# The down projection of a gated MLP in seven block products per pair of token tiles, on eight Trainium2 cores

### Which function is being tuned?

```python
x = layernorm(x + wavelet_attention(x))          # D = 1024
# feed-forward part, HIDDEN = 3072, int8 weights scaled by 1/127
gate = x @ w_gate.T / 127
up   = x @ w_up.T / 127
h    = silu(gate) * up                           # 16384 x 3072
y    = layernorm(x + h @ w_down.T / 127)         # the down stage is h @ w_down.T
```

### What was edited?

The down stage works on pairs of token tiles. For a pair, the 2 x 2 blocks of h (two tiles by two halves of 12 hidden chunks) times the 2 x 2 blocks of the down weights (two halves of the chunks by two halves of the columns) are formed from seven products of 12 matmuls. Two products take h blocks and two weight blocks that VectorE has overwritten with sums, three take sums kept in tiles of their own (`hs`, `tf`). ScalarE copies banks to `yb` and to another bank, VectorE adds and subtracts these copies into banks, and then scales and adds the residual as before. VectorE forms 5 sums of h per pair, 9 sums of weights per half, and 6 sums of weights in place once. The tile of the weight sums shares memory with the gate and up weight slots and the silu tiles, so the loads of the first two quads of the second half wait for the last down products. The first layer norm's late tiles and the down weight's loads move to earlier quads. The sums for the second half's first quad move to the last pair.

```diff
--- before.py
+++ after.py
@@ -109,24 +106,49 @@
     o_w = o_x1n + 32768
     wslot = [at16("t_w0", o_w, 7168), at16("t_w1", o_w + 14336, 7168)]
...
     slab = at16("t_slab", o_w, 16 * 1024)
-    o_t = o_w + 28672
...
-    haar = at16("t_haar", o_s + 20480, 128)
-    assert o_s + 20480 + 256 <= AB
+    haar = at16("t_haar", o_t + 12288, 128)
+    assert o_t + 12288 + 256 <= AB
+    h3 = h.rearrange("p (c t) -> p c t", t=1024)
+    wd3 = wd.rearrange("p (c d) -> p c d", d=D)
+
+    def h_block(pair, r, k):
+        o = 256 * (pair % 4) + 128 * r
+        return h3[:, NK * k:NK * (k + 1), o:o + 128]
+
+    def h_slot(pair, name):
+        order = {"s1": 0, "s7": 1, "s6": 2, "free": 3}
+        for _ in range(pair % 4):
+            order = {"s7": order["free"], "s6": order["s1"], "s1": order["s7"], "free": order["s6"]}
+        return hs[:, order[name]]
+
+    def w_block(k, n):
+        return wd3[:, NK * k:NK * (k + 1), TG * n:TG * (n + 1)]
 
...
@@ -260,6 +290,8 @@
             w = wslot[j % 2]
             if j < 2:
                 e.wait_ge(s_proj, (48, 60)[j])
+            elif j in (NQ, NQ + 1):
+                e.wait_ge(s_dn, 7 * 3 + (4, 6)[j - NQ])
             else:
                 e.wait_ge(s_gu, _gu_done(j - 2, "Q4u"))
             e.dma_start(out=w[:, 0:3072], in_=wgu_d[j % NQ][:, 0:3072]).then_inc(s_wgu[j % 2], 16)
...
 
         for j in range(2, 2 * NQ):
             wgu_load(j)
-            if j in (4, 6, 8, 10):
-                rstd_pool(10 + j // 2)
+            if j in (3, 4, 5, 6):
+                rstd_pool(9 + j)
             if j in (2, 3):
                 wd_load(j)
-            elif j in (11, 12):
-                wd_load(j - 11)
+            elif j in (7, 8):
+                wd_load(j - 7)
 
...
@@ -412,18 +444,67 @@
             else:
                 bank, opens = GU_C[u], False
             w = w_form(j, m, 0 if u == "g" else 1)
-            x = x_form[m]
+            x = x_form(j // NQ, m)
             for kk in range(4):
                 mm = e.matmul(pb[bank], w[:, 128 * kk:128 * (kk + 1)], x[:, kk, :],
                               start=(opens and kk == 0), stop=(kk == 3), skip_group_check=True)
             mm.then_inc(s_gu, 1)
+
+        def down_product(bank, left, right, opens):
+            for c in range(NK):
+                yield c
+                mm = e.matmul(pb[bank], left[:, c], right[:, c], start=(opens and c == 0), stop=(c == NK - 1),
+                              skip_group_check=True)
+            mm.then_inc(s_dn, 1)
+
+        def down_pair(pair):
+            hh, first, second = pair // 4, pair % 4 == 0, pair % 4 == 1
+            a, b, cc, d = DN_BANKS[pair % 2]
+            done = 4 * NQ * (hh + 1)
+            if first:
+                e.wait_ge(s_silu, done)
+                e.wait_ge(s_wp, 6)
+                e.wait_ge(s_h, done - 4)
+            elif second:
+                e.wait_ge(s_cp, done)
+                e.wait_ge(s_h, done)
+            else:
+                e.wait_ge(s_y2, 4 * (pair - 2) + 1)
+                e.wait_ge(s_pc, 2 * (pair - 2) + 1)
+            for c in down_product(a, h_block(pair, 0, 0), w_block(0, 1), True):
+                if first and c == NK - 1:
+                    e.wait_ge(s_h, done - 1)
+            if not first and not second:
+                e.wait_ge(s_y2, 4 * (pair - 2) + 2)
+                e.wait_ge(s_pc, 2 * (pair - 2) + 2)
+            for c in down_product(b, h_block(pair, 1, 1), w_block(1, 0), True):
+                pass
+            e.wait_ge(s_hp, 5 * pair + 2)
+            e.wait_ge(s_p3, pair + 1)
+            for c in down_product(a, h_block(pair, 0, 1), w_block(1, 1), False):
+                pass
+            e.wait_ge(s_hp, 5 * pair + 5)
+            e.wait_ge(s_dw, pair + 1)
+            e.wait_ge(s_tf, 9 * hh + 3)
+            for c in down_product(cc, h_slot(pair, "s1"), tf[:, 0], False):
+                pass
+            for c in down_product(b, h_block(pair, 1, 0), w_block(0, 0), False):
+                pass
+            e.wait_ge(s_zd, pair + 1)
+            for c in down_product(cc, h_slot(pair, "s7"), tf[:, 1], False):
+                if first and c % 4 == 0:
+                    e.wait_ge(s_tf, 9 * hh + 4 + c // 4)
+            for c in down_product(d, h_slot(pair, "s6"), tf[:, 2], False):
+                if first and c % 4 == 0:
+                    e.wait_ge(s_tf, 9 * hh + 7 + c // 4)
 
...
@@ -467,26 +550,8 @@
         for hh in range(2):
             for q in range(NQ):
                 quad(NQ * hh + q)
-            if hh == 0:
-                e.wait_ge(s_wd, 64)
-            for tt in range(8):
-                t = 8 * hh + tt
-                for n in range(2):
-                    if tt >= 3:
-                        e.wait_ge(s_y2, 2 * (t - 3) + n + 1)
-                    elif tt == 0 and n == 0:
-                        e.wait_ge(s_silu, 4 * NQ * (hh + 1))
-                    for i, hc in enumerate(HO):
-                        if tt == 0 and n == 0:
-                            if i == 0:
-                                e.wait_ge(s_h, 4 * NQ * (hh + 1) - 4)
-                            if i == HCN - 2:
-                                e.wait_ge(s_h, 4 * NQ * (hh + 1))
-                        mm = e.matmul(pb[_down_bank(t, n)],
-                                      h[:, hc * 1024 + 128 * tt:hc * 1024 + 128 * (tt + 1)],
-                                      wd[:, D * hc + TG * n:D * hc + TG * (n + 1)],
-                                      start=(i == 0), stop=(i == HCN - 1))
-                    mm.then_inc(s_dn, 1)
+            for pair in range(4 * hh, 4 * hh + 4):
+                down_pair(pair)
 
...
@@ -575,13 +640,44 @@
             if j == 0:
                 e.wait_ge(s_y1, 32 - 4 * i)
             elif j == NQ:
-                e.wait_ge(s_y2, 16)
+                e.wait_ge(s_y2, 12 + 4 * i)
             e.activation(out=pb[GU_D[u]], in_=pb[GU_C[u]], func=AF.Copy, bias=0.0, scale=-1.0).then_inc(s_z, 1)
 
         def silu(j, i, bank):
             if j > 0:
                 e.wait_ge(s_h, 4 * (j - 1) + i + 1)
+            if j == NQ:
+                e.wait_ge(s_dn, 7 * 4)
             e.activation(out=sg[i], in_=pb[bank], func=AF.Silu, bias=0.0, scale=S_DEQ).then_inc(s_silu, 1)
+
+        def m3_copy(pair):
+            t = 2 * pair
+            e.wait_ge(s_dn, 7 * pair + 1)
+            if pair % 4 == 0:
+                e.wait_ge(s_h, 4 * NQ * (pair // 4 + 1))
+            if t >= NY:
+                e.wait_ge(s_yst[(NT + t) % NY], 16 * (t // NY))
+            e.activation(out=ybt(NT + t)[:, 0:TG], in_=pb[DN_BANKS[pair % 2][0]], func=AF.Copy,
+                         bias=0.0, scale=1.0).then_inc(s_p3, 1)
+
+        def down_corner(pair, i):
+            t = 2 * pair + i
+            e.wait_ge(s_dn, 7 * pair + (3, 5)[i])
+            if i == 0:
+                e.wait_ge(s_dw, pair + 1)
+            elif t >= NY:
+                e.wait_ge(s_yst[(NT + t) % NY], 16 * (t // NY))
+            e.activation(out=ybt(NT + t)[:, TG * i:TG * (i + 1)], in_=pb[DN_BANKS[pair % 2][i]], func=AF.Copy,
+                         bias=0.0, scale=1.0).then_inc(s_pc, 1)
+
+        def down_z(pair):
+            cc, d = DN_BANKS[pair % 2][2:4]
+            e.wait_ge(s_dn, 7 * pair + 4)
+            if pair % 4 == 1:
+                e.wait_ge(s_h, 4 * NQ * (pair // 4 + 1))
+            elif pair % 4 >= 2:
+                e.wait_ge(s_y2, 4 * (pair - 2) + 4)
+            e.activation(out=pb[d], in_=pb[cc], func=AF.Copy, bias=0.0, scale=1.0).then_inc(s_zd, 1)
 
         for hh in range(2):
             for q in range(NQ):
@@ -602,9 +698,14 @@
                 e.wait_ge(s_fin, 4 * j + 2)
                 silu(j, 3, GU_D["g"])
                 corner_copy(j, 3)
-            for tt in range(8):
-                if NT + 8 * hh + tt != NT + 7:
-                    rstd(NT + 8 * hh + tt)
+            for pair in range(4 * hh, 4 * hh + 4):
+                m3_copy(pair)
+                down_corner(pair, 0)
+                down_z(pair)
+                down_corner(pair, 1)
+                rstd(NT + 2 * pair)
+                if pair != 3:
+                    rstd(NT + 2 * pair + 1)
 
...
@@ -697,14 +800,91 @@
                 e.tensor_tensor(out=w[:, 0:4:3], in0=w[:, 0:4:3], in1=w[:, 1:2].to_broadcast([128, 2, 1024]),
                                 op=ALU.add).then_inc(s_wf, 1)
             else:
+                if j == NQ:
+                    e.wait_ge(s_dn, 7 * 3 + 6)
                 e.tensor_tensor(out=w[:, 6], in0=w[:, 1], in1=w[:, 2], op=ALU.subtract).then_inc(s_wf, 1)
+
+        def wd_in_place(i):
+            c = slice(4 * (i % 3), 4 * (i % 3) + 4)
+            e.wait_ge(s_wd, 64)
+            out, b = ((w_block(0, 1), w_block(1, 1)), (w_block(1, 0), w_block(0, 0)))[i // 3]
+            e.tensor_tensor(out=out[:, c], in0=out[:, c], in1=b[:, c], op=ALU.subtract).then_inc(s_wp, 1)
+
+        def wd_sum(hh, s, i):
+            c = slice(4 * i, 4 * i + 4)
```

(227 more changed lines are left out.)

### What does the profiler show before the change?

How to read it: one execution, slowest core, us unless ns; L and a number is a source line. 1 busy time by engine, 2 the same in 40 slices (tenths; PEclk the granted TensorE clock), 3 DMA queues, 4 the chain that set the end, 5 groups by cost and what they waited for, 6 DMA issues and landing times.

```text
span 659.0 us, 9737 instructions; the slowest of 8 cores (655.5 to 659.0 us)
## 1 busy us (share of the span) xinstructions
PE 632.0 (96%) x2949; PEld 290.9 (44%) x3008; DVE 416.1 (63%) x696; ACT 230.6 (35%) x508; POOL 65.8 (10%) x127
## 2 busy tenths in 40 slices
PE   1799999999999999999999999999999999999996
PEld 1445444444444444444444444444444444444442
DVE  1345455677897888888753545587877778433333
ACT  2435423223015555555541000165555554310000
POOL 6910000300001011011110000000001000000000
PEclk9999999999999999999999999999999999999999
DMA  8999996396203532131478101022312211001011
GB/s 196 210 241 211 156 151 85 100 154 130 33 1 120 200 110 83 65 129 65 161 231 152 65 33 64 32 96 73 120 65 99 93 65 65 1 32 65 38 58 64
DMA packets 35235, 67.77 MB, mean 103 GB/s; under 512 B 19184, under 2 KB 19184, under 8 KB 34672
## 3 DMA queue, kind: packets, MB, share of 16 engines
q0 software_dynamic: 13248, 46.14, 28.2%
q1 hardware_dynamic: 21936, 21.01, 12.0%
HBM read 45.12 MB, written 8.39 MB: 81 GB/s over the span
## 4 chain that ended last, share of the span: by engine, by line
PE 92%; DMA 3%; issue 1%; DVE 1%; SPq 1%; ACT 0%; DVEq 0%; ACTq 0%
PE pb L417 42%; PE pb L485 25%; PE pb L342 16%; PE pb L349 8%; DMA t_xr<-xn 3%; PE pb L327 1%; SPq L205 1%; ACT t_sg L584 0%; DVE t_w L693 0%; SPq L210 0%; ACT t_xh L496 0%; DVE pb L721 0%; DVE t_xbf L614 0%; DVE t_bst L664 0%; DVE t_yb L829 0%
## 5 line engine op out<-in xcount | busy, mean ns | idle before, releaser
L417 PE MATMUL pb<-t_x1T,t_w 128*128 128x512 bf16 x753 | 172.8, 379 | 0.8
L485 PE MATMUL pb<-t_wd,t_h 128*128 128x512 bf16 x752 | 165.2, 379 | 0.8
L417 PE MATMUL pb<-t_tx,t_w 128*128 128x512 bf16 x565 | 131.6, 379 | 0.6
L342 PE MATMUL pb<-t_xh,t_slab 128*128 128x512 bf16 x501 | 115.3, 388 | 2.9 <-ACT t_xh L496 2.3
L485 PEld LDWEIGHTS pb<-t_wd,t_h 128*128 128x128 bf16 x768 | 75.2, 98 | 90.6
L417 PEld LDWEIGHTS pb<-t_x1T,t_w 128*128 128x128 bf16 x768 | 75.1, 98 | 90.7 <-issue 0.3
L417 PEld LDWEIGHTS pb<-t_tx,t_w 128*128 128x128 bf16 x576 | 56.2, 98 | 68.4 <-issue 1.3
L342 PEld LDWEIGHTS pb<-t_xh,t_slab 128*128 128x128 bf16 x512 | 50.6, 100 | 64.2 <-issue 7.4
L517 ACT ACTIVATE t_rs<-t_mv,t_cons 128x1 f32<-128x1 f32 x27 | 8.0, 295 | 194.4 <-DVE t_mv L668 194.4
L728 DVE TENSOR_TENSOR pb<-pb,t_yb 128x512 f32<-128x512 f32 x96 | 63.7, 694 | 15.2 <-PE pb L417 14.8
L829 DVE SCALAR_TENSOR_TENSOR t_yb<-pb,t_x1n 128x512 f32<-128x512 f32 x32 | 22.1, 691 | 78.6 <-PE pb L485 78.6
(11 more groups left out here) (51 smaller groups left out, 393.5 us busy)
## 6 DMA issues: line engine op xcount, KB each, us to landing
t_w<-wgu POOLq DMA_DIRECT2D x24, 768.0 KB, 4.1
t_xr<-xn SPq DMA_DIRECT2D x16, 512.0 KB, 13.4
t_xr<-bout POOLq DMA_DIRECT2D x16, 512.0 KB, 57.7
y<-t_yb SPq DMA_DIRECT2D x15, 512.0 KB, 2.6
t_w<-wgu POOLq DMA_DIRECT2D x24, 256.0 KB, 3.1
t_wd<-wd POOLq DMA_DIRECT2D x4, 1536.0 KB, 7.3
t_slab<-wq POOLq DMA_DIRECT2D x8, 256.0 KB, 19.7
t_slab<-wv POOLq DMA_DIRECT2D x8, 256.0 KB, 21.3
```

The source lines that it names most:

```text
L342: mm = e.matmul(pb[2 * (b % 2) + si], slabt(c, si)[:, 128 * kk:128 * (kk + 1)], xh[:, u // 2, kk, TG * (u % 2):TG * (u % 2 + 1)], start=(k ...
L417: mm = e.matmul(pb[bank], w[:, 128 * kk:128 * (kk + 1)], x[:, kk, :], start=(opens and kk == 0), stop=(kk == 3), skip_group_check=True)
L485: mm = e.matmul(pb[_down_bank(t, n)], h[:, hc * 1024 + 128 * tt:hc * 1024 + 128 * (tt + 1)], wd[:, D * hc + TG * n:D * hc + TG * (n + 1)], ...
```

### How fast was the old version?

| what | before |
|---|---|
| median of 3 runs | 660.46 us (660.23 to 661.14) |
| profiled execution, its own time | 660.55 us |
| span of its slowest core | 659.0 us (655.5 to 659.0) |
| TensorE busy | 632.0 us (96%) |
| VectorE busy | 416.1 us (63%) |
| ScalarE busy | 230.6 us (35%) |
| chain that ended last, share on TensorE | 92% |
| granted TensorE clock, slowest core | 0.996 of full |

### What was predicted before the run?

TensorE was taken to bound the down stage, busy 82.4 of 82.8 us per half. The terms summed as 660.5 - 20.7 + 10.2 + 3.0 + 1.6 + 1.2 = 655.8 us; predicted 655.5 us, range 648.5 to 660.5.

### Faster or slower?

Change in run time: +2.1%.

The changed kernel takes 674.42 us (median) against 660.42 us for the kernel before, timed beside it: the ratio is 1.0206, with a 95% interval of 1.0188 to 1.0224. It is 14.0 us slower, outside the predicted range and on the other side of the kernel before. One of the changed kernel's four timed executions (740.76 us) ran with a lower clock on one die; the medians here count such executions, the ratios leave them out, and by the ratio the kernel is 13.6 us slower.

A forecast was written before the change was run, and what follows sets the result against it.

The forecast's parts named there:

- saving of 20.7 us: Down stage: 48 fewer matmuls per half at 0.216 us each remove 10.4 us per half, 20.7 us in all, all on the path.
- the stalls of the second pairs: Each half's second pair: third product waits for VectorE, rstd and a 0.6 us copy, about 5.1 us per half, 10.2 in all.
- the fuller quads and the other pairs: Fuller early gate and up quads and steady down-stage pairs, where VectorE was said to keep up: 1.2 us together.
- The change of halves: Between halves: next quad's weight sums stand behind the reads after the sixth of the last pair's seven products, about 3 us.
- The end: Kernel's end: a correction (0.7 us) and a norm of the other tile stand ahead of the last read, 1.6 us.
- strongest way to a slower kernel: Down stage: steady pairs also miss, 1 us of stall in each of six more pairs, down weights landing late; about 663 us.
- ScalarE's order alone: Down-stage rival: the copy's place on ScalarE alone causes the stalls; moving it gains some 10 us per half, about 655 us.
- TensorE itself is slower in this form: Rival set before the experiments: TensorE is slow for its clock or the place of its tiles; no chance given.

### Why was the prediction wrong?

**The main cause.** Taking an eighth of the down stage's matmuls away should have saved 20.7 us, and the kernel became 14.0 us slower, because VectorE's work for the sums fell into chains that TensorE waits on. The largest piece is the six weight sums that VectorE forms in each half's first pair of token tiles: with these twelve sums left out the kernel took 660.65 us against 674.42 us with them, 13.8 us less. With them VectorE joined the pair's last statistics 10.5 us after TensorE had ended the pair, and without them 5.5 us after; ScalarE's rstd waits for VectorE's statistics, ScalarE's bank copy for the next pair stands behind that rstd, and TensorE waited 7.08 and 6.75 us for the copy. The order on ScalarE is a second link of the same chain: with only the copy moved ahead of the second tile's rstd the kernel took 665.25 us, 9.2 us less.

**The steps that failed.** The prediction summed a saving of 20.7 us and costs of 16.0 us. Three of its costs were wrong: the stalls of the second pairs, put at 10.2 us, were 13.8 us; the slower matmuls behind TensorE's waits were not in the sum and took 5.7 us more; and the fuller quads and the other pairs, put at 1.2 us with no working, cost about 10 us.

**The saving was right.** One matmul takes 0.216 us, so 96 fewer are 20.7 us. With the twelve sums of the first pairs and the six in-place sums left out, the copy ahead of rstd, the first layer norms in their old quads and the table load early, the four pairs of a half took 73.5 us against 82.8 us before, and the kernel 648.81 us. No run here has all the sums and is faster than the kernel before. The Trainium skill, "TensorE: Matmul & The Clock Gate", section "Wait — 56ns, not 53.3ns?", puts the start-to-start of such a matmul at 215.7 ns at full clock; the trace agrees, with 2.59 us for 12 (215.8 ns each).

**The stall was found, and sized too small.** The prediction named the chain (VectorE's backlog, rstd, the copy behind it, the third product of the second pair) and put it at 5.1 us per half. It was 7.08 and 6.75 us, 3.6 us more in all. A part left out was the table load of 1.28 us between silu and the first Ln of the down stage; VectorE, waiting for the rstd behind it, was idle 1.15 us. With a dummy Ln ahead of the stage the waits were 5.47 and 5.52 us, and the kernel 2.2 us faster. The load was in the kernel before too: VectorE waited 2.07 us for that rstd, but it was idle for 43.9 and 52.3 us of the two down stages, and TensorE waited for nothing there. The Trainium skill, "ScalarE: Activation LUTs", section "What ACT_TABLE_LOAD costs", gives about 1283 ns for the load itself, and the trace agrees (1.28 us); its further 1380 ns of drain does not show here, where the Ln starts 1.30 us after the load's start and ScalarE is idle before it.

**The clock was not in the sum.** The prediction priced waits at their length. After the 7.08 us wait the next 12 matmuls took 3.95 us in place of 2.59 us; after the 6.75 us one they took 5.08 us, and the 12 behind them 3.05 us; after 2.92 us of waiting at the change of halves the first 16 took 4.80 us in place of 3.45 us. These are 1.4 + 3.0 + 1.35 = 5.7 us, with a granted clock of 0.60, 0.50 and 0.71 in the stretches of the 12, the 12 and the 16 matmuls. After waits of 1.7 us in the run without the weight sums, the matmuls behind them were at full speed. Two cautions go with the 5.7 us. It is that of the slowest core: behind the same 6.75 us wait six of the eight cores took 3.9 to 4.0 us for their 12 matmuls. And the 1.35 us at the change of halves hid another wait: on the one core whose clock stayed at full level there, TensorE waited 1.03 us for VectorE's correction instead, and the stretch took 4.64 us, only 0.16 us less than 4.80 us:

```profile
428.27 3.61 PE L449 MATMUL pb<-t_x1T,t_w 128*128 128x512 bf16 x16 [2.92 <-DVE t_w L800]
432.91 3.61 PE L449 MATMUL pb<-t_x1n,t_w 128*128 128x512 bf16 x16 [1.03 <-DVE pb L903]
```

**Quads and steady pairs were priced at 1.2 us and cost about 10 us.** This is the largest miss. The quads of the first half, the twelve blocks of its gate and up products, grew by 4.3 us (145.3 to 149.6): about 2.5 us in the four that got a norm and a tile's statistics each, about 2.1 us in the two that got two in-place sums of the down weights each. VectorE's work in such a quad (11.3 us) is less than the 12.1 us of matmuls, but it also waits 1.03 us for ScalarE in every quad. With the norms in their old quads and the in-place sums left out the kernel took 669.65 us, 4.8 us less. The pairs that were called steady took 18.8 us each (the last 19.2) and the first pairs 19.1 and 18.95 us, against 18.1 us of matmuls: about 5 us in all. The prediction gave ScalarE's copy some 0.5 us to spare there; it was 0.54 us late. With the copy ahead of the second tile's rstd the waits of the third and fourth pairs were gone; the first pairs' waits of 0.58 and 0.70 us, where the copy stands first in any case, stayed.

**The smaller terms.** The change of halves was forecast at 3 us and was a wait of 2.92 us, for the next quad's weight sums. The end was forecast at 1.6 us longer and was 2.1 us longer (6.8 to 8.9 us).

The misses add up in the profiled executions. The forecast summed to 4.7 us less than before, and the span grew by 13.3 us (659.0 to 672.3), so 18.0 us have to be found. They are 3.6 us for the stalls, 5.7 us for the slower matmuls and 0.5 us for the end; then, over the 1.2 us forecast, 4.3 us for the first half's quads, 5.0 us for the six other pairs and 0.3 and 0.5 us for what is left in the second pairs and the second half's quads, 8.9 us; less 0.1 us at the change of halves and 0.6 us by which the stage ahead of the quads happened to be shorter. The medians differ from the forecast sum of 655.8 us by 18.6 us.

The prediction's strongest way to a slower kernel, 663 us, held waits of 1 us in the six other pairs and down weights that land late. The waits came, at 0.5 to 0.9 us each, and VectorE waited 0.45 us once for the down weights. The 663 us was still too low, since the larger stall, the slower matmuls and the quads came on top.

**Rivals that fell.** ScalarE's order alone is not the whole cause: with the copy moved ahead, 2.60 us of waiting for it (it still stood behind the first rstd) and 1.08 us of waiting for VectorE's addition stayed in the second pair. That TensorE itself is slower in this form is not so either: it took 73.5 us per half once the waits were gone, and in the changed kernel itself a product of two tiles of sums took 2.59 us for its 12 matmuls at full clock, as any other. The effects overlap, so the single gains (9.2, 13.8, 4.8 and 2.2 us, 30.0 in sum) are more than the 25.6 us of all four together.

### What carries over to other kernels?

Whether trading matmuls for vector work pays is settled stage by stage: the vector work has to fit behind the matmuls pair by pair, in program order. It did not in this kernel: here some 28 us of VectorE's work (346.9 to 376.6 us in the trace, less 1.9 us idle) stood between the start of a half's first pair and the addition for its second, against the 18 us of matmuls of one pair, while VectorE was idle over a quarter of the kernel's span. Before counting an engine's idle time as free, see what ends it; a wait for another engine that itself waits for this one recurs in every round. Put copies that TensorE waits for ahead of small operations that wait for statistics, move table loads to where the engine is idle, and price a long wait with slower matmuls behind it, 1.3 to 3.0 us here for each wait of 6.7 to 7.1 us.

### What was unexpected of the hardware?

- The length of a wait did not settle alone whether the clock fell. In the run with only the copy moved ahead, the matmuls behind the second half's wait of 2.6 us were slower on all eight cores, but on one core those behind a wait of 2.80 us in the first half ran at full speed. After waits of 1.7 to 1.9 us, in the run without the weight sums, they were slower on none. After the same wait of 2.92 us at the change of halves they were slower on seven cores of the changed kernel and, in the run with the sums left out, the copy moved, the old quads and the early table load, on two: there the next 16 matmuls took 4.7 and 4.9 us, and on the other six they ran at full speed.
- In the second half of the changed kernel, on its slowest core, the 12 matmuls behind the 6.75 us wait took 0.423 us each (5.08 us) at a granted clock of 0.50, nearly twice the 0.216 us at full clock, so they ran at 1.2 GHz. The Trainium skill, "TensorE: Matmul & The Clock Gate", section "Wait — 56ns, not 53.3ns?", gives 426.7 ns at 1.2 GHz, and the trace agrees within 1%.
- A VectorE operation that reads what the one ahead of it wrote starts later than one that doesn't: the statistics of a bank start 0.79 us after the operation that wrote it (357.09 to 357.88), and the independent one after them 0.61 us later, though the statistics and the operation ahead of them last about the same (0.69 and 0.68 us).
